# Delta sublayer: the steps that close a unit share blocks with the next unit's first three levels

**Profile.** The page is one execution under the profiler, slowest core; times in us unless marked ns, Lnnn a source line. Parts: engine busy times, 40 slices in busy tenths (PEclk is TensorE's granted clock), DMA queues, the critical chain, the costliest instruction groups (busy, mean ns, idle before and its releaser), DMA issues. The chain is left out here.

```text
span 3744.3 us, 88994 instructions
## 1 busy us (share of the span) xinstructions
PE 3417.2 (91%) x35122; PEld 2784.6 (74%) x35122; DVE 2364.8 (63%) x6005; ACT 1895.3 (51%) x4671; POOL 800.3 (21%) x814
## 2 busy tenths in 40 slices
PE   6989888999999999999997898997999877769998
PEld 5777766888888888888886677775788755547887
DVE  4666646787877787777774566665555455645554
ACT  3555435666666666666663454554444233434442
POOL 2332312222222232222232232321000010100000
PEclk9999989999999999999998899998999988979999
DMA  5000000000000000000001200000000000000000
GB/s 214 1 1 1 1 9 19 20 22 19 19 19 19 19 19 19 19 19 19 19 19 58 106 1 1 1 1 1 1 1 1 1 1 1 1 1 1 1 1 23
DMA packets 51616, 67.75 MB, mean 18 GB/s; under 512 B 4994, under 2 KB 40322, under 8 KB 49666
## 3 DMA queue, kind: packets, MB, share of 16 engines
q1 hardware_dynamic: 51202, 62.05, 5.2%
HBM read 59.48 MB, written 2.56 MB: 17 GB/s over the span
## 5 line engine op out<-in xcount | busy, mean ns | idle before, releaser
L1285 DVE SCALAR_TENSOR_TENSOR d_acc<-d_raw,d_taps,d_acc 128x255 f32<-128x255 f32 (+2 forms) x1152 | 642.8, 599 | 146.7 <-ACT d_raw L1275 133.1
L1510 ACT COPY d_power<-bank 128x768 f32<-128x768 f32 x320 | 259.0, 810 | 217.2 <-PE bank L1503 217.2
L2291 ACT ACTIVATE m_probs<-bank,m_nmax 128x128 f32<-128x128 f32 (+1 forms) x512 | 166.2, 436 | 266.0 <-DVE m_nmax L2283 266.0
L1273 ACT ACTIVATE d_acc<-bank,d_tap_bias,d_taps 128x256 f32<-128x256 f32 x384 | 196.0, 561 | 167.1 <-PE bank L1254 160.6
L698 POOL TENSOR_TENSOR a_q<-a_rope 64x512 f32<-64x512 f32 x128 | 163.3, 1276 | 277.0 <-DVE a_rope L688 236.6
L738 ACT ACTIVATE a_area<-bank,a_nmax 128x128 f32<-128x128 f32 x256 | 93.6, 366 | 174.6 <-DVE a_nmax L729 174.4
L688 DVE TENSOR_TENSOR a_rope<-bank,a_sinT 32x512 f32<-32x512 f32 x256 | 177.4, 693 | 5.7
L765 ACT COPY a_area<-bank 128x512 f32<-128x512 f32 (+1 forms) x260 | 138.3, 580 | 73.6 <-PE bank L756 72.5
L675 PE MATMUL bank<-a_latT,a_wq 128*128 128x256 f32 x512 | 166.9, 408 | 6.7 <-DVE a_rope L688 4.5
L183 POOL TENSOR_TENSOR rstd<-var_eps,minus_half 128x2 f32<-128x2 f32 x64 | 45.9, 717 | 554.9 <-DVE var_eps L165 418.6
L1313 POOL TENSOR_TENSOR d_qT<-d_acc,d_sigm 128x512 f32<-128x512 f32 x64 | 84.4, 1319 | 368.0 <-ACT d_sigm L1295 368.0
(11 more groups left out here) (294 smaller groups left out, 9370.7 us busy)
## 6 DMA issues: line engine op xcount, KB each, us to landing
d_alpha<-d_alpha_rows SPq DMA_DIRECT2D x64, 256.0 KB, 3.5
d_g_decay<-d_running_rows SPq DMA_DIRECT2D x32, 258.0 KB, 3.4
a_w_o<-in_a_w_o SPq DMA_DIRECT2D x2, 2048.0 KB, 16.6
a_area<-in_a_q_nope SPq DMA_DIRECT2D x2, 1536.0 KB, 8.1
x<-in_x SPq DMA_DIRECT2D x8, 256.0 KB, 16.6
d_wk<-in_d_wk SPq DMA_DIRECT2D x1, 2048.0 KB
d_wq<-in_d_wq SPq DMA_DIRECT2D x1, 2048.0 KB
d_wv<-in_d_wv SPq DMA_DIRECT2D x1, 2048.0 KB
```

The costliest lines, as they stand in the source:

```text
L1273: nc.scalar.activation(acc[:, r % 3, j], b_proj[:, j * T:(j + 1) * T], ACT.Identity, scale=taps[:, r // 2, h, 3:4], bias=tap_bias[:, r // ...
L1285: last = nc.vector.scalar_tensor_tensor(out=acc[:, r % 3, j, d:T], in0=raw[:, r % 2, j, 0:T - d], scalar=taps[:, r // 2, h, 3 - d:4 - d], ...
L1510: nc.scalar.copy(power[:], b_step[:, :, 0:3 * P]).then_inc(g.step_out, 1)
L2291: last = nc.scalar.activation(probs[:, s % 2, i, cols], heads[:, i, cols], ACT.Exp, bias=nmax[:, s % 2, t, i:i + 1])
```

**Timings so far.**

| what | before |
| --- | --- |
| time, median of 3 (lowest to highest) | 3744.82 us (3743.2 to 3748.74) |
| span of the profiled execution | 3744.3 us |
| loop of the units in it | about 592 to 2021 us |
| from 600 to 2000 us: TensorE matmul, VectorE, ScalarE, GpSimd busy | 1380.95, 1096.29, 896.98, 392.77 us |
| a pair of units, 792.85 to 837.50 us | 44.65 us, TensorE busy 44.13 us, VectorE 35.59 us |
| wait of the corner's matmuls for ScalarE, 600 to 2000 us | 12.4 us in 31 waits |
| start to next start on TensorE: first level, a middle level, level 4, projection, transposes of k | 0.99, 0.85, 0.78, 1.83 to 1.93, 0.53 us |
| six tap instructions in the timeline, least to most | 2.69 to 4.60 us |
| product of the key's sigmoid (line 1308) | 0.69 us |

**Reference program.**

```python
q = _silu(_dwconv_causal(x @ Wq, conv_q_w, conv_q_b))   # k and v likewise
...
alpha = jax.nn.sigmoid(x @ Wa + ba)
beta = jax.nn.sigmoid(x @ Wb + bb)
def step(S, inp):
    qt, kt, vt, at, bt = inp
    err = jnp.einsum('bhvk,bhk->bhv', S, kt) - vt
    S = at[..., None, None] * S - bt[..., None, None] * err[..., None] * kt[:, :, None, :]
    o = jnp.einsum('bhvk,bhk->bhv', S, qt)
    return (S, o)
...
o = (o - mu) * jax.lax.rsqrt(var + 1e-05) * ln_w + ln_b
g = jax.nn.sigmoid(x @ Wg).reshape(B, T, H, DV)
return (o * g).reshape(B, T, H * DV) @ Wo
```

**Modification.** A unit now has five blocks instead of eight. The sixth level, the corner and the join of a unit are put behind the first, second and third level of the next unit, in the same block, and have one PSUM stretch of their own (the fourth quarter of the two banks); one ScalarE turn copies out both. The last unit's three closing steps stand in blocks without a level. Everything that needs a unit's inverse moves back, so the transpose of the normalised output, its gate and its projection come two units behind and the loop has one more round. The order of all four engines' loops is written anew; those of TensorE and VectorE are shown, ScalarE's and GpSimd's follow them. In ScalarE's loop a block's turn stands behind the evacuation of the projection that precedes it. The number of matmuls and copies is the same.

```diff
@@ -1046,7 +1046,7 @@
-STEPS = LEVELS + 2
+BLOCKS = LEVELS - 1
...
-        def step_pe(pe, u, l):
-
-            if l == 0:
+        def block_pe(pe, u, l):
+
+
+            if l == 0 and u < UNITS:
                 pe.wait_ge(g.n_ready, u + 1)
-            need(pe, g.step_out, STEPS * u + l)
+            need(pe, g.step_out, BLOCKS * u + l)
+            if u < UNITS:
+                last = level_pe(u, l)
+            if u > 0 and l < 3:
+                last = (last_level_pe, corner_pe, join_pe)[l](u - 1)
+            last.then_inc(g.step_in_psum, 1)
+
+        def block_act(act, u, l):
+            act.wait_ge(g.step_in_psum, BLOCKS * u + l + 1)
+            if u > 0 and l == 0:
+                need(act, g.y_in_psum, u - 2)
+            if u > 0 and l < 3:
+                last = (last_level_act, corner_act, join_act)[l](u - 1)
+            if u < UNITS:
+                last = nc.scalar.copy(power[:], b_step[:, :, 0:3 * P])
+            last.then_inc(g.step_out, 1)
+
...
+
+        def last_level_pe(u):
+            for pair in range(2):
+                for s, r in TILES:
+                    uT = power[half(r), s, 2 * P + pair * HALF:2 * P + (pair + 1) * HALF]
+                    t = power[half(r), s, pair * P + HALF:(pair + 1) * P]
+                    last = nc.tensor.matmul(lhsT=uT, rhs=t, start=True, stop=True,
+                                            **place(s, r, 3 * P + pair * HALF, HALF))
+            return last
...
-        def join_act(act, u):
-            act.wait_ge(g.step_in_psum, STEPS * (u + 1))
+                last = nc.tensor.matmul(b_step[half(0), c, 3 * P + pair * HALF:3 * P + (pair + 1) * HALF],
+                                        corner[half(c), 0, half(pair)], corner[half(c), 1, half(pair)],
+                                        start=True, stop=True, tile_position=(c * HALF, 0),
+                                        skip_group_check=True)
+            return last
+
+        def join_act(u):
             heads = tT[half(0), u % 2, :, half(1)].rearrange("p (q s) t -> p s q t", s=2)
-            nc.scalar.copy(heads, b_step[half(0), :, 0:P].rearrange("p s (q t) -> p s q t", q=2))\
-                .then_inc(g.step_out, 1)
+            return nc.scalar.copy(heads, b_step[half(0), :, 3 * P:4 * P]
+                                  .rearrange("p s (q t) -> p s q t", q=2))
...
-                for u in range(UNITS + 1):
-                    e, n, q = u - 1, u % CHUNKS, rounds_of(u)
-                    live = u < UNITS
+                for u in range(UNITS + 2):
+                    e, f, n, q = u - 1, u - 2, u % CHUNKS, rounds_of(u)
+                    live, open_ = u < UNITS, u <= UNITS
+                    if open_:
+                        block_pe(pe, u, 0)
+                    if f >= 0:
+                        oT_pe(pe, f)
+                    if n == CHUNKS - 2 and u + 2 < UNITS:
+                        ab_pe(pe, u // CHUNKS + 1)
+                    if q is not None:
+                        project_pe(pe, q)
+                    if f >= 0 and f % 2 == 0:
+                        ks_pe(pe, f)
+                    if open_:
+                        block_pe(pe, u, 1)
                     if live:
-                        step_pe(pe, u, 0)
-                    if e >= 0:
-                        y_pe(pe, e)
+                        v_pe(pe, u)
                     if u + 1 < UNITS:
                         kk_pe(pe, u + 1)
-                    if n == CHUNKS - 2 and u + 2 < UNITS:
-                        ab_pe(pe, u // CHUNKS + 1)
-                    if live:
-                        step_pe(pe, u, 1)
-                    if q is not None:
-                        project_pe(pe, q)
-                    if live:
-                        step_pe(pe, u, 2)
-                    if e >= 0:
-                        o_pe(pe, e)
-                        if e % 2 == 0:
-                            state_pe(pe, e)
-                    if live:
-                        step_pe(pe, u, 3)
+                    if f >= 0:
+                        out_pe(pe, f)
+                    if open_:
+                        block_pe(pe, u, 2)
                     if q is not None:
                         project_pe(pe, q + 1)
+                    if 0 <= e < UNITS:
+                        y_pe(pe, e)
+                    if live:
+                        qk_pe(pe, u)
+                        block_pe(pe, u, 3)
                     if u + 1 < UNITS:
                         n_pe(pe, u + 1)
-                    if live:
-                        v_pe(pe, u)
-                        step_pe(pe, u, 4)
+                    if 0 <= e < UNITS:
+                        o_pe(pe, e)
                     if q is not None:
                         project_pe(pe, q + 2)
+                    if live:
+                        block_pe(pe, u, 4)
                     if live and u % 2 == 0:
                         k_pe(pe, u)
-                    if e >= 0 and e % 2 == 0:
-                        ks_pe(pe, e)
-                    if live:
-                        step_pe(pe, u, 5)
-                    if e >= 0:
-                        oT_pe(pe, e)
-                    if live:
-                        qk_pe(pe, u)
-                        corner_pe(pe, u)
                     if q is not None:
                         project_pe(pe, q + 3)
-                    if live:
-                        join_pe(pe, u)
-                    if e >= 0:
-                        out_pe(pe, e)
+                    if 0 <= e < UNITS and e % 2 == 0:
+                        state_pe(pe, e)
                     if n == CHUNKS - 3 and u + 3 < UNITS:
...
-                for u in range(UNITS + 1):
-                    e, n, G = u - 1, u % CHUNKS, u // 2
+                for u in range(UNITS + 2):
+                    e, f, n, G, odd = u - 1, u - 2, u % CHUNKS, u // 2, u % 2
                     ahead = G + 1 if G + 1 < ALL_GROUPS and u < UNITS else None
+                    if f >= 0:
+                        o_normal_dve(dve, f)
+                    if odd and ahead is not None:
+                        taps_dve(dve, ahead, 3)
                     if u + 1 < UNITS:
                         decay_dve(dve, u + 1)
-                        if u % 2 == 1:
+                        if odd:
                             last_dve(dve, u + 1)
-                    if u % 2 == 1 and ahead is not None:
-                        taps_dve(dve, ahead, 3)
-                    if e >= 0 and e % 2 == 0:
-                        yw_dve(dve, e)
-                    if n == 1 and u > 1:
-                        residual_dve(dve, u // CHUNKS - 1)
+                    if n == CHUNKS - 2 and u + 2 < UNITS:
+                        ab_dve(dve, u // CHUNKS + 1)
+                    if ahead is not None:
+                        taps_dve(dve, ahead, 4 if odd else 0)
+                    if f >= 0 and f % 2 == 0:
+                        rhs_dve(dve, f)
                     if u + 1 < UNITS:
                         nT_dve(dve, u + 1)
-                    if u % 2 == 0 and ahead is not None:
-                        taps_dve(dve, ahead, 0)
-                    if n == CHUNKS - 2 and u + 2 < UNITS:
-                        ab_dve(dve, u // CHUNKS + 1)
-                    if e >= 0:
-                        o_stats_dve(dve, e)
-                    if e >= 0 and u % 2 == 0:
-                        o_normal_dve(dve, e)
+                    if n == 1 and 1 < u < UNITS:
+                        residual_dve(dve, u // CHUNKS - 1)
+                    if not odd and ahead is not None:
+                        silu(dve, ahead, 0)
+                    if 0 <= e < UNITS and e % 2 == 0:
+                        yw_dve(dve, e)
                     if ahead is not None:
-                        taps_dve(dve, ahead, 1 if u % 2 == 0 else 4)
-                    if e >= 0 and u % 2 == 1:
-                        o_normal_dve(dve, e)
-                    if u % 2 == 0 and ahead is not None:
-                        silu(dve, ahead, 0)
-                    if e >= 0 and e % 2 == 0:
-                        rhs_dve(dve, e)
-                    if ahead is not None:
-                        taps_dve(dve, ahead, 2 if u % 2 == 0 else 5)
+                        taps_dve(dve, ahead, 5 if odd else 1)
                     if u < UNITS:
                         pT_dve(dve, u)
...
```

More of the change, by code:

```diff
@@ L1359, in nT_dve @@
             dve.wait_ge(g.beta_ready, u // CHUNKS + 1)
-            need(dve, g.step_in_psum, STEPS * (u - 2) + 1)
+            need(dve, g.step_in_psum, BLOCKS * (u - 2) + 1)
             for j in range(GH):
@@ L1376, in n_act @@
             act.wait_ge(g.n_in_psum, u + 1)
-            need(act, g.step_in_psum, STEPS * (u - 2) + LEVELS + 1)
+            need(act, g.step_in_psum, BLOCKS * (u - 1) + 2)
             nc.scalar.copy(wide(n0[:, u % 2]), b_kk[:, :]).then_inc(g.n_ready, 1)
@@ L1409, in v_act @@
             need(act, g.y_in_psum, u - 1)
```

(142 more changed lines are left out.)

**Estimate beforehand.** TensorE, busy 1380.95 of 1400 us, was taken to set the time. Per pair 3.0 + 0.6 - 2.3 = +1.3 us, times 32 = +42 us, plus about 3 us of draining: 3790 us, range 3730 to 3832.

**Outcome.** Run time went up by 1.6%.

The kernel after takes 3804.22 us (median of 4 runs, 3800.97 to 3806.58) against 3744.01 us before: a ratio of 1.016, 95% interval 1.0145 to 1.0174, so 60 us slower. The profiled execution spans 3804.8 us. The 60 us lie in the loop of the units: from the first to the last copy of a level block it takes 1487.0 us (594.3 to 2081.3) instead of 1428.8 us (591.7 to 2020.5), 58.2 us more. From the start of the last of these copies to the start of the last output product it is another 20.4 us instead of 17.4.

The account below looks back on a forecast made before the run.

Parts of the forecast that it names:

- What goes: On TensorE, per pair of units: excursions into 64x64 tiles 1.6 us, corner wait 0.4 each, shorter waits 0.3; 2.3 us saved.
- its chance of coming out faster: Taps at 2.7 us, excursion nearer 0.35 us: wait 2.1 us, 0.7 us a pair saved, 3722 us; faster by over 0.2%: 0.2.
- The wait: TensorE, at the transpose of the normalised output behind the next unit's first block, waits about 3.0 us once a pair.
- VectorE's chain from the projection to the normalised output: From an even unit's third projection: evacuation 1.6, six taps 3.6, product 0.7, normalisation 1.36, hand-overs about 0.2; 7.4 us.
- TensorE's own way: TensorE's work meanwhile: last level block 0.65, k 0.53, a projection 1.9, joined first block 1.3; 4.4 us.
- Odd units: In odd units the statistics, GpSimd's power and the normalisation end some 0.6 us late.
- the draining: One more round of draining, added to the loop's loss: about +3 us.

**Why the prediction was right, and which terms were off.**

The forecast was slower, 3790 us in a range of 3730 to 3832 us; measured were 3804.22 us against 3744.01 us.

**The main cause.** TensorE, busy for 1380.95 of 1400 us before, runs in order, and the change made it wait for a result that VectorE's order brings late. TensorE transposes an odd unit's normalised output right behind the first block of the next odd unit, while VectorE normalises that output only behind the last round of taps and the second key product in the turn of the even unit in between. From the end of the third projection in the even unit's turn VectorE's result takes 7.65 us, TensorE arrives after 4.88 us and stands for 2.77 us, once in each pair of units (3.42 us when VectorE also has a layer norm to write). With the normalisation alone moved ahead of those taps, five blocks and all else kept, the kernel took 3702.57 us: 101.6 us less than after, and 42 us less than before. With TensorE's order alone mended, a projection ahead of that transpose, it took 3734.89 us. Neither the fused blocks nor their joint copies cost the time; it is the distance between the two orders.

**What goes.** The forecast took 2.3 us off TensorE's own time in a pair: six excursions from 128x128 work into 64x64 tiles at 0.27 us, 0.4 us of the corner's wait, 0.3 us of shorter waits. The trace gives 2.55 us: 44.64 us before, and 42.09 us after when its waits are taken off. This step held, a little small, but its parts were divided wrongly: TensorE's idle time in a pair before was 0.52 us in all (44.65 us less 44.13 us busy), not 0.7, so by estimate an excursion was worth about 0.35 us, which the forecast named only as its chance of coming out faster. The Trainium skill says in "TensorEngine Tiling (Array Packing)", Key Properties, that a change of the tiling mode drains TensorE. The trace agrees in that the same matmuls took 2.55 us less in six visits fewer, of which 0.39 us were the corner's wait; no run measured the drain by itself.

**The wait.** Forecast 3.0 us a pair, measured 2.77 us in three pairs of four and 3.42 us in the fourth, 2.9 us in the mean. VectorE's chain from the projection to the normalised output was put at 7.4 us and is 7.65: the six taps, taken at their mean of 3.6 us, need 4.08 us here, and the rest a little less than forecast. Two GpSimd products of 1.18 and 1.37 us run beside those taps, and the two taps beside them last 0.93 and 1.40 us against some 0.48 us of the others. Where no GpSimd instruction ran beside them, six taps took 2.70 us, and with one product beside them, in the kernel that normalises ahead of the taps, 3.47 us. The Trainium skill says in "SBUF — State Buffer", Who interferes with whom, that a VectorE instruction with two inputs in SBUF contends with a GpSimd instruction that reads SBUF. The trace agrees with that; no run here took those products away. TensorE's own way was put at 4.4 us and is 4.88, mostly because the fourth projection waits 0.36 us for the evacuation of the third. The forecast had both numbers for that wait, an evacuation of 1.6 us and 0.65 + 0.53 us of work between the two projections, and did not set them against each other.

**Odd units.** The statistics, power and normalisation that VectorE and GpSimd do in an odd unit's turn were forecast to end 0.6 us late for the transpose that follows; measured were 0.27 us in three pairs of four and nothing in the fourth, 0.2 us in the mean. This term was three times too large.

**The step that was missing.** The forecast charged the wait with its own length alone. After it TensorE's granted clock can fall: behind one such wait it was 0.54, near the lower of its two levels of 1.2 and 2.4 GHz, and behind 19 of 30 such waits the projection that followed took 2.73 to 3.47 us instead of 1.89. With the wait filled by matmuls that nobody reads, the delay was the same and the kernel took 3775.9 us, 28.3 us less: 0.9 us a pair. The Trainium skill, "TensorE: Matmul & The Clock Gate", Part 1, puts it as "the default state is throttled, and activity releases the throttle". The trace agrees, with 1.00 granted over the loop where the wait was filled and 0.54 in the stretch behind a wait that was not, though behind 11 of the 30 the projection was not slow.

**The sum.** By pair: -2.55 of work, +2.9 of the wait, +0.2 in odd units, +0.35 at the projection, +0.9 of clock, which is +1.8 us, times 32 = 58 us, and the loop did grow by 58.2 us; the draining grew by 3.0 us as forecast. That even spread over 32 pairs is a simplification: in the middle of the loop 29 pairs grew by 2.0 us each, 58 us, which is about the same sum with the clock at 1.0 us (19 slow pairs of 30, 1.6 us each), and the pairs at the ends added next to nothing. The forecast had +1.3 us a pair: the late odd units, three times too large, made up for part of the clock and of the projection's wait, which were not in it. So the direction and the wait that decides were foreseen, the clock was not, and the closeness of the time owes something to terms that cancelled, which was luck.

**What to carry to other kernels.**

Where engines work in order, moving an instruction on one engine moves a deadline on another: follow the new consumer back through the producer's queue, with all that stands ahead of it there, before counting what the move saves. A wait of 2.8 us here was larger than all that fusing three blocks saved, and one line moved on VectorE turned 1.6% slower into 1.15% faster. On TensorE, price a wait of a few microseconds with the slower matmuls that can follow it. Filling the wait got that part back both times here: with six matmuls that nobody reads, and with a projection that left 0.42 us of it (1.06 us with the layer norm), the granted clock was 1.00 over the loop.

**What had not been expected of the hardware.**

After standing idle for 2.8 to 3.4 us between dense stretches TensorE ran its next projection slowly in 19 of 30 cases, with a granted clock of 0.54 and 0.53 in the two stretches that were read; in the other 11 such a wait cost nothing more. Behind all seven waits of 3.42 us the projection was slow, behind those of 2.77 or 2.78 us in 12 of 23; what decides there was not tried. Six added matmuls a pair that nobody reads made the kernel 28 us faster, because they kept that clock at 1.00.
